# Constant rows of two loops added in PSUM by TensorE instead of by GpSimd and VectorE

### Which function is being tuned?

```python
# second convolution of L0: h is the first convolution's output after relu
agg = segment_sum(h[src], dst) / max(cnt, 1)
x = x + agg @ L0_gnn_W2l + h @ L0_gnn_W2r + L0_gnn_b2
h = maximum(layernorm(x), 0)
# L1
ew = silu(edge_attr_50 @ We1 + be1) @ We2 + be2
agg = segment_sum(h[src] * ew, dst)
x = x + h + silu(agg @ Wn1 + bn1) @ Wn2 + L1_gnn_bn2
h = maximum(layernorm(x), 0)
# L2, a node without edges: aggregated is 0 and u[batch] is one row for all
x = x + relu(h @ W2_first + (u0 @ W2_last + b2))    # the bracket is c2
```

### What does the change do?

Three rows, `L0_gnn_b2`, `L1_gnn_bn2` and `c2`, are split in setup into three bf16 parts each, repeated four times, and put on three partitions. In the two loops a product of a 3x128 matrix of ones (bf16) with the 3x512 parts opens the PSUM bank (`start=True`), and the products that were there accumulate onto it. GpSimd's sums on `xo`, `xn` (second convolution) and `xh` (first layer) go, and VectorE's sum of `c2` with the node product goes; the operation behind it now reads PSUM. The next node product waits for that operation (`node_x_done`) where it waited for the sum (`node_t`).

```diff
+        parts = {name: sb("parts_" + name, [3, J, D], BF16) for name in ("L0_gnn_b2", "L1_gnn_bn2", "c2")}
+        three_ones = sb("three_ones", [3, P], BF16)
...
 # setup, SyncE
+                        sp.wait_ge(parts_done, 1)
+                        n_before = n_loads[0]
+                        for i, name in enumerate(parts):
+                            for n in range(3):
+                                load(parts[name][n:n + 1, :, :], row_part[0:1, 3 * i + n, :, :])
                         sp.wait_ge(loads, 16 * n_loads[0])
+                        n_loads[0] = n_before
 # setup, VectorE
+                        dve.wait_ge(parts_step, 1)
+                        n = 1
+                        for i, row in enumerate((rows["L0_gnn_b2"], rows["L1_gnn_bn2"], c2)):
+                            left = row[0:1, :].unsqueeze(1).to_broadcast([1, J, D])
+                            for m in range(3):
+                                last = dve.tensor_copy(row_part[0:1, 3 * i + m, :, :], left).then_inc(parts_step, 1)
+                                n += 1
+                                if m < 2:
+                                    dve.wait_ge(parts_step, n)
+                                    dve.tensor_tensor(row_left[0:1, 2 * i + m, :, :], left, row_part[0:1, 3 * i + m, :, :],
+                                                      ALU.subtract).then_inc(parts_step, 1)
+                                    n += 1
+                                    dve.wait_ge(parts_step, n)
+                                    left = row_left[0:1, 2 * i + m, :, :]
...
-        def products(pe, bank, left, right):
+        def products(pe, bank, left, right, added=None):
+            if added is not None:
+                add_parts(pe, bank, added)
             for j in range(J):
-                last = pe.matmul(bank[:, j * D:(j + 1) * D], left[:, j * P:(j + 1) * P], right, start=True, stop=True)
+                last = pe.matmul(bank[:, j * D:(j + 1) * D], left[:, j * P:(j + 1) * P], right, start=added is None,
+                                 stop=added is None or j == J - 1)
             return last
+
+        def add_parts(pe, bank, name):
+
+            pe.matmul(bank[:, :], three_ones[:, :], parts[name][:, :, :].rearrange("a j d -> a (j d)"), start=True,
+                      stop=False)
 # second convolution, GpSimd
-                        def add_bias(g, k, s, first):
-                            wait_on_pool(pool, x_landed[s], 16 * (k + 1))
-                            pool.tensor_tensor(jd(xo[:, s, :]), jd(xo[:, s, :]), across(rows["L0_gnn_b2"][:, :]),
-                                               ALU.add).then_inc(biased, 1)
-                            for n in range(2):
-                                wait_on_pool(pool, xn_landed[2 * s + n], 16 * (k + 1))
-                                t = jd(xn[:, 2 * s + n, :])
-                                pool.tensor_tensor(t, t, across(rows["L0_gnn_b2"][:, :]), ALU.add
-                                                   ).then_inc(node_biased[n], 1)
-                        ring_loop(pool, NG, 2, [(1, fetch), (3, add_bias)])
+                        ring_loop(pool, NG, 2, [(1, fetch)])
 # second convolution, VectorE
-                            dve.wait_ge(biased, g + 1)
+                            dve.wait_ge(x_landed[s], 16 * (k + 1))
...
-                                dve.wait_ge(node_biased[n], g + 1)
+                                dve.wait_ge(xn_landed[2 * s + n], 16 * (k + 1))
 # second convolution, TensorE
+                            add_parts(pe, psum[5], "L0_gnn_b2")
...
-                                products(pe, psum[6 + n], yn_t[:, 2 * s + n, :], weights["L0_gnn_W2r"][:, :]
-                                         ).then_inc(node_mm[n], 1)
+                                products(pe, psum[6 + n], yn_t[:, 2 * s + n, :], weights["L0_gnn_W2r"][:, :],
+                                         "L0_gnn_b2").then_inc(node_mm[n], 1)
 # first layer, GpSimd (the sums of k1 on xn stay)
-                            wait_on_pool(pool, xh_landed[s], 16 * (k + 1))
-                            pool.tensor_tensor(jd(xh[:, s, :]), jd(xh[:, s, :]), across(rows["L1_gnn_bn2"][:, :]),
-                                               ALU.add).then_inc(biased, 1)
 # first layer, VectorE
-                            dve.wait_ge(biased, g + 1)
+                            dve.wait_ge(xh_landed[s], 16 * (k + 1))
...
-                                dve.tensor_tensor(jd(x3[:, i, :]), jd(psum[7][:, :]), across(c2[:, :]), ALU.add
-                                                  ).then_inc(node_t, 1)
-                                dve.wait_ge(node_t, 2 * g + m + 1)
-                                dve.scalar_tensor_tensor(x3[:, i, :], x3[:, i, :], 0.0, flat(xn[:, 2 * s + m]), ALU.max,
+                                dve.scalar_tensor_tensor(x3[:, i, :], psum[7][:, :], 0.0, flat(xn[:, 2 * s + m]), ALU.max,
                                                          ALU.add).then_inc(node_x_done, 1)
 # first layer, TensorE
+                            add_parts(pe, psum[5], "L1_gnn_bn2")
...
-                                    pe.wait_ge(node_t, 2 * g + m)
-                                products(pe, psum[7], hn_t[:, m, :], w_2[:, 0, :]).then_inc(node_mm, 1)
+                                    pe.wait_ge(node_x_done, 2 * g + m)
+                                products(pe, psum[7], hn_t[:, m, :], w_2[:, 0, :], "c2").then_inc(node_mm, 1)
```

More of the change, by code:

```diff
@@ L246, in setup @@
             silu_done = sem("setup_silu")
+            parts_done = sem("setup_parts")
+            parts_step = sem("setup_parts_step")
             n_loads = [0]
@@ L257, in setup @@
                 minus_ones = phase.enter_context(nc.sbuf_tensor("minus_ones", [1, KEYS], F32))
+                row_part = phase.enter_context(nc.sbuf_tensor("row_part", [1, 9, J, D], BF16))
+                row_left = phase.enter_context(nc.sbuf_tensor("row_left", [1, 6, J, D], F32))
                 zeros_16 = phase.enter_context(nc.sbuf_tensor("zeros_16", [1, 2], BF16))
@@ L296, in _ @@
                         pool.memset(zeros_16[:, :], 0.0).then_inc(consts, 1)
+                        pool.memset(three_ones[:, :], 1.0)
                         pool.wait_ge(consts, 7)
@@ L332, in _ @@
                         dve.tensor_tensor(c1[:, :], psum[0][:, 0:1], cols["L2_gnn_b1"][:, :], ALU.add).then_inc(vec, 1)
-                        dve.tensor_tensor(c2[:, :], psum[1][:, 0:D], rows["L2_gnn_b2"][:, :], ALU.add).then_inc(vec, 1)
+                        dve.tensor_tensor(c2[:, :], psum[1][:, 0:D], rows["L2_gnn_b2"][:, :], ALU.add).then_inc(parts_step, 1)
                         dve.tensor_tensor(k1[:, :], psum[2][:, 0:D], rows["L1_gnn_bn2"][:, :], ALU.add
                                           ).then_inc(vec, 1)
+                        dve.wait_ge(parts_step, 1)
[12 more added lines that the diff above has]
+                                    left = row_left[0:1, 2 * i + m, :, :]
+                        dve.wait_ge(parts_step, n)
+                        dve.engine_nop().then_inc(parts_done, 1)
                     @block.scalar
@@ L1055, in second_convolution @@
             xn_landed = sem4("c2_xn_landed")
-            biased = sem("c2_biased")
-            node_biased = sem2("c2_node_biased")
             relu_done = sem("c2_relu_done")
@@ L1306, in multiply @@
                                 pe.wait_ge(x_done, g)
+                            add_parts(pe, psum[5], "L0_gnn_b2")
                             for j in range(J):
                                 o = psum[5][:, j * D:(j + 1) * D]
-                                pe.matmul(o, in_order(sums[:, s, :], j), weights["L0_gnn_W2l"][:, :], start=True,
+                                pe.matmul(o, in_order(sums[:, s, :], j), weights["L0_gnn_W2l"][:, :], start=False,
                                           stop=False)
                                 last = pe.matmul(o, yo_t[:, s, j * P:(j + 1) * P], weights["L0_gnn_W2r"][:, :],
-                                                 start=False, stop=True)
+                                                 start=False, stop=j == J - 1)
                             last.then_inc(x_mm, 1)
@@ L1344, in first_layer @@
             x_mm = sem("l1_x_mm")
-            biased = sem("l1_biased")
             node_biased = sem("l1_node_biased")
@@ L1356, in first_layer @@
             node_mm = sem("l1_node_mm")
-            node_t = sem("l1_node_t")
             node_x_done = sem("l1_node_x_done")
@@ L1647, in multiply @@
                                 pe.wait_ge(x_done, g)
+                            add_parts(pe, psum[5], "L1_gnn_bn2")
                             for j in range(J):
                                 last = pe.matmul(psum[5][:, j * D:(j + 1) * D], in_order(z_t[:, s % 2, :], j),
-                                                 weights["L1_gnn_Wn2"][:, :], start=True, stop=True)
```

(1 more changed line is left out.)

### Where does the old version spend its time?

How to read it: one execution, slowest core, us unless ns; L and a number is a source line. 1 busy time by engine, 2 the same in 40 slices (tenths; PEclk the granted TensorE clock), 3 DMA queues, 4 the chain that set the end, 5 groups by cost and what they waited for, 6 DMA issues and landing times. The chain is left out here.

```text
span 4016.3 us, 62195 instructions
## 1 busy us (share of the span) xinstructions
PE 2685.5 (67%) x13260; PEld 2062.2 (51%) x13260; DVE 2814.7 (70%) x6864; ACT 1852.5 (46%) x4372; POOL 2535.9 (63%) x2374
## 2 busy tenths in 40 slices
PE   4666305666666777767777774888885998980554
PEld 1333105565566777745555553666663555550443
DVE  7877415655556999967778785888885776766554
ACT  0444215555554666647777773444443555550000
POOL 0455326655546888847777773777775777760677
PEclk9888757777777888878888886998897999995555
DMA  0788995656556999967777774777775555542554
GB/s 19 196 219 216 142 54 164 173 177 175 166 182 232 344 342 344 347 211 239 248 254 238 243 254 152 254 265 258 265 265 166 158 161 165 159 148 33 167 159 131
DMA packets 719683, 811.80 MB, mean 202 GB/s; under 512 B 239080, under 2 KB 434078, under 8 KB 719596
## 3 DMA queue, kind: packets, MB, share of 16 engines
q1 hardware_dynamic: 625292, 660.32, 55.6%
q0 software_dynamic: 69056, 150.30, 12.1%
q10 hardware_dynamic: 25248, 0.20, 0.6%
HBM read 440.93 MB, written 395.29 MB: 208 GB/s over the span
## 5 line engine op out<-in xcount | busy, mean ns | idle before, releaser
L236 POOL DMA_INDIRECT l_hs<-h_table,l_idx x392 | 405.0, 1033 | 278.7 <-PE bank L228 111.0
L236 POOL DMA_INDIRECT c_xs<-x_table,c_idx_a x196 | 184.9, 943 | 280.7 <-issue 114.2
L2557 POOL DMA_INDIRECT out<-l_o,l_row x196 | 216.5, 1105 | 163.5 <-DVE l_o L2600 106.7
L584 POOL DMA_INDIRECT sorted_edges<-sort_edge_in,sort_place_u x196 | 193.8, 989 | 176.1 <-DMA sort_edge_in<-edge_rows 105.7
L1026 PE MATMUL bank<-w_L_gnn_W1l,c_sums 128*128 128x128 f32 x392 | 134.7, 446 | 242.1 <-issue 187.9
L1855 POOL DMA_INDIRECT out<-l_ot,l_out_idx x196 | 223.0, 1138 | 67.5 <-issue 57.3
L236 POOL DMA_INDIRECT c_ys<-y_table,c_idx x196 | 202.3, 1032 | 98.7 <-issue 49.1
L2157 POOL DMA_INDIRECT by_source<-sc_line,sc_place_u x196 | 213.6, 1090 | 69.9 <-issue 67.5
L1026 PEld LDWEIGHTS bank<-w_L_gnn_W1l,c_sums 128*128 128x128 f32 x392 | 109.7, 328 | 252.6 <-issue 252.2
L236 POOL DMA_INDIRECT sc_xs<-x_table,sc_idx x196 | 188.1, 960 | 77.8 <-issue 60.5
L236 POOL DMA_INDIRECT c_xd<-x_table,c_idx_b x196 | 185.7, 947 | 59.8 <-issue 59.4
(11 more groups left out here) (346 smaller groups left out, 9514.4 us busy)
## 6 DMA issues: line engine op xcount, KB each, us to landing
c_xn<-x SPq DMA_DIRECT2D x196, 256.0 KB, 6.4
x_table<-l_x SPq DMA_DIRECT2D x147, 256.0 KB, 4.3
x_table<-x SPq DMA_DIRECT2D x49, 512.0 KB
y_table<-c_yn SPq DMA_DIRECT2D x98, 256.0 KB, 5.0
c_yn<-y_table SPq DMA_DIRECT2D x98, 256.0 KB, 5.9
h_table<-c_hn SPq DMA_DIRECT2D x98, 256.0 KB, 6.9
x_bare<-c_xhn SPq DMA_DIRECT2D x98, 256.0 KB
l_xn<-x_bare SPq DMA_DIRECT2D x98, 256.0 KB, 2.8
```

The source lines that it names most:

```text
L236: pool.indirect_dma_start(into[:, s, j, :], None, table_ap, bass.IndirectOffsetOnAxis(ap=idx[:, s, j:j + 1], axis=0)).then_inc(done, 16)
L584: pool.indirect_dma_start(sorted_edges, bass.IndirectOffsetOnAxis(ap=place_u[:, s, a:a + 1], axis=0), edge_in[:, s, a, :], None).then_inc( ...
L2557: pool.indirect_dma_start(out, bass.IndirectOffsetOnAxis(ap=row[:, s, j:j + 1], axis=0), o[:, s % 2, j, :], None).then_inc(written[s % 2], 16)
```

### How fast was the old version?

| what | value |
| --- | --- |
| time, median of 3 runs | 4019.67 us (4013.53 to 4027.32) |
| profiled execution, time | 4018.0 us |
| profiled execution, span | 4016.3 us |
| mean granted TensorE clock | 0.809 of full |
| busy: PE, DVE, ACT, POOL | 2685.5, 2814.7, 1852.5, 2535.9 us |
| loop of the second convolution | about 1240 to 1740 us of the span |
| loop of the first layer | about 1760 to 2460 us of the span |
| setup | up to about 21 us of the span |
| GpSimd L1165, bias on `xo` | x49, 1297 ns mean |
| GpSimd L1170, bias on `xn` | x98, 1539 ns mean |
| GpSimd L1460, bias on `xh` | x49, 1275 ns mean |
| VectorE L1536, `c2` on the node product | x98, 691 ns median |

### Did it help?

Slower: a run takes 3.0% more time than it did.

The change makes the kernel slower: 4141.03 us (median of 4 runs, 4139.82 to 4148.52) against 4020.89 us before on the same chips, ratio 1.0297 with a 95% interval of 1.0276 to 1.0318. The profiled execution took 4148.5 us, span 4146.8 us, mean granted clock of TensorE 0.805 (before 0.809). GpSimd and VectorE did become less busy (2277.9 and 2588.2 us, from 2535.9 and 2814.7), TensorE more (2851.0 from 2685.5).

A forecast was written before the change was run, and what follows sets the result against it. The prediction took DMA engines to bound the second convolution and a ring of waits the first layer. 4019.67 + 20 (products) + 12 (setup) - 5 - 5 (one gain per loop) = 4042 us; predicted 4040 us, 80% between 4003 and 4060.

The forecast's parts named there:

- the wrong step: Second convolution: DMA engines set the pace; three GpSimd sums a group go, bytes stay the same, gain at most 5 us.
- The ring forecast: First layer: waits through VectorE's node sum, TensorE's list, ScalarE's copy and root, and VectorE's reciprocal set the pace.
- The term for the products: First layer: two of three new products join the pacing waits, 0.4 us a group, +20 us.
- 5 us of gain beside it: First layer: the scan's stall (2978 ns mean) shrinks, reaching the pacing waits in few groups, about -5 us.
- Setup: Behind c2: 13 to 15 dependent one-partition VectorE operations of about 0.5 us and nine small transfers, +12 us.
- The strongest other way: First layer: VectorE's stalls behind GpSimd, over 1 us of each scan, set the pace; 0.8 us a group goes, giving 3985 us.

### Why was the prediction wrong?

The prediction said 4040 us (4003 to 4060), slower; the direction held and the size did not: 4141 us. The main cause is that three products of ones in every group of each of the two loops were put on TensorE, which stands in the ring of waits of both. With all of them left out, and everything else of the change in, the kernel took 4028.9 us, ratio 0.9966 against before on the same chip (4041.83 us), where the change has 1.0297. By the traces they take 47.4 us in the second convolution and 77.8 us in the first layer, and in the first layer about half of this is TensorE's granted clock, which stays at half for longer.

- **Second convolution: the wrong step.** The prediction gave this loop up to 5 us of gain, since the DMA engines were 0.99 busy at 343 GB/s, and counted no cost for TensorE at all. Measured: 40.2 us slower. The DMA engines were full before, and without the products they are again (1.00, 345 GB/s, 527.6 us), but that hid next to nothing: TensorE and VectorE wait for each other there (all products of a group, VectorE's last node sum, six measurements, the scan, the next products). The three products of a group take 1.10 us to the starts behind them (0.31 us each at the full clock, up to 0.53 at half), 54 us in 49 groups, and 47.4 were measured from no products to all. Three products of 32 columns, 17 us in all, cost 3.7 us: the loop takes up some 13 us of such work and hardly more. The mean clock is not the reason here, it was 0.83 before and 0.85 in the change. The wait of TensorE for the scan, which was in the waits before (2.6 us a group), was no slack: it is part of that ring, and 2.25 us of it stay with the products and without.
- **First layer: the ring was right, its price was not.** The ring forecast (TensorE's list, ScalarE's copy and root, VectorE's reciprocal and node sum, back to TensorE) held, and so did the point that two of three products lie on it: the product of the first half alone cost 1.3 us, the same product ahead of the second half 23.1 us. The term for the products was 20 us with 5 us of gain beside it; measured are 77.8 us and 10.3 us of gain, net 67.5. A product was taken at 0.26 us and partly hidden; it is 0.31 us, since its own weight load of 0.09 us isn't hidden. That is the smaller part: two of them are 30 us in 49 groups.
- **The term that was missing is TensorE's clock.** Ahead of the change the granted clock falls to 0.50 (1.2 of 2.4 GHz) in 28 of the 29 groups between 1950 and 2350 us for 3.4 us, some 1 us after TensorE resumes from its longest wait. With the product for the edge rows alone every such stretch lasts 6.8 us or more, and the mean clock of the loop is 0.77 instead of 0.87. The edge weight stage (f32, 512 columns) then takes 1.87 us instead of 0.96 where the half clock covers it, and in the other groups it is the second node product that takes 1.98 instead of 0.97. With this one product alone in the two loops the kernel took 4118.36 us, ratio 1.0193, and the first layer 84.4 us more than without products; its own time at the full clock and the later start of the next stage are 0.42 us a group, 21 us, and the rest, some 64 us, are stages behind or ahead of it, and the product itself, that ran at the half clock. With the same product issued two stages earlier, inside TensorE's wait, the kernel took 4015.22 us, ratio 0.9985, and the first layer was back at 692.6 us with its clock at 0.87. In the change with its three products the ring grew by 1.69 us a group, of which 0.74 us (0.17 + 0.48 + 0.09 in three stages whose work is the same) and 0.10 in the product for the edge rows itself (0.41 instead of 0.31) are clock, about half. The single costs (1.3, 23.1 and 84.4 us) add up to more than the 77.8 us of all three, so they can't be added: where the half clock falls shifts with every product.
- **What stays open** is why the chip grants half the clock for twice as long with this product. It isn't the wait: TensorE waited 2.4 to 2.5 us with it and without it, and the kernel with the product inside the wait (2.1 to 2.2 us left) ran like the one without products. It isn't the longer run of products alone either: the product ahead of the second node half lengthens the same run by as much, and there 24 of 28 stretches at half stayed at 3.4 us.
- The Trainium skill, "TensorE: Matmul & The Clock Gate", section "What's actually happening", says that the throttled state is the default and that recent activity of the engine releases it. This case agrees in so far as the half clock without products appears about 1 us after each wait of 2.4 to 2.5 us. With the product for the edge rows the half clock doubled behind waits of the same length, so how long TensorE idled does not by itself tell here how long the clock stays at half.
- **Setup: nearly right.** 12 us were forecast and 14.5 came: 15 operations of 0.41 and 0.68 us, and 5.7 us of issuing nine transfers, one after another, which had been put too low.
- **The strongest other way** (VectorE's stalls behind GpSimd pace the first layer, 0.8 us a group to be had) did not come true. The stalls were real: the scan fell from 2978 to 1286 ns. Without products of ones the loop gained 10.3 us (703.0 to 692.7), but not from group to group: twelve groups before, from 1958 to 2122 us, start 13.65 us apart, and so do those without products. The 3985 us given for this way also leave out the 20 us for the products: 4019.67 + 12 - 5 - 39 is 3988.
- The 8 us behind the two loops were not looked into; the runs without or with few products have 1548.8 to 1556 us there, the kernel before 1553.8 and the change 1562.1.

### What carries over to other kernels?

Before work is moved to an engine that is "only" 75% busy, ask where in its list the new instruction will stand: behind a wait that paces the loop it cost at least its own time here, ahead of that wait or inside it next to nothing (1.3 us in 49 groups, or none). A full engine or full DMA engines do not say how far away the next limit is; work that distance out for a group before giving it away. And price an addition to TensorE's list with the granted clock of the stages behind it, stage by stage: 0.3 us of product cost 1.7 us a group in one place, and the same 0.3 us one stage earlier, right behind the wait, 0.5 us.

### What did the runs show of the hardware?

- In the first layer the granted clock was at 0.50 for 3.4 us in each of 29 groups without products of ones, and for 6.8 us or more with one product of 0.3 us added behind TensorE's wait, although TensorE had no idle gap around that stretch in the group looked at (busy 8.60 of 8.60 us) and its wait was as long as before (2.4 to 2.5 us). The stretch also changed its place: it began 0.9 to 1.2 us after the wait without the product, and with it by turns about 1 us before the end of the wait and about 1 us after it.
- What a stage loses by it differs: the edge weight stage (f32, 512 columns) took 1.87 us instead of 0.96, the attribute turn (f32, eight records of 128 columns) 1.88 instead of 1.01, and the products of the edge rows (f32, eight records of 128 columns) 1.88 to 2.17 us at any clock from 0.50 to 0.72.
- A product with 3 rows of bf16 and 512 columns took 0.30 to 0.32 us to the next start, of which 0.09 us is the load of its 3x128 weights. The Trainium skill, "TensorE: Matmul & The Clock Gate", section "Back-to-back issue gap", states about 216 ns for an isolated product of 512 columns at the full clock; with the 0.09 us of weight load from the trace that is an estimated 0.31 us, and the trace agrees.
- GpSimd's sums held up VectorE's sums of two SBUF tiles and left those with one operand in PSUM alone: in the second convolution the sum of two SBUF tiles (L1235 before) took 1361 ns with them and 676 after, the sum on PSUM (L1201) 681 and 691. The Trainium skill, "SBUF — State Buffer", section "Who interferes with whom", says that a VectorE instruction with two SBUF inputs contends with a GpSimd instruction that reads SBUF, and one with at most one SBUF input does not; the trace agrees with both (1361 against 676 ns, 681 against 691).
